# Expert sums of two tiles from PSUM on DVE, and latent scores that read the by-head buffers in place

## The diff under test

For tiles 2 and 3 ACT and POOL no longer touch the expert products: DVE reads each from PSUM, multiplies by the gate and adds to the sum in one instruction. The buffers `mq` and `mk` (the latent queries and keys regrouped by group of 8 tokens) are gone, with POOL's two instructions that wrote them: the score matmuls read the by-head buffers, in which neighbouring columns of a group lie 16 elements apart. What POOL added there (a pattern that keeps tokens apart) is now written into the by-head buffers by ACT, in place of zeros, before the DMAs bring the heads. The latent maxima go to their row straight from `mmax` by DMA, without PE's transpose and DVE's copy. The reload of x waits for two tiles' sums instead of four. The order of steps on every engine is new; in it value products stand ahead of the output projection at the end.

```diff
 ORDER = {
     "sp": """
-        stack mark stack*2 rows stack vstore ebload heads vstore heads*3 rows vrel*3 rows vrel mrow rows oback*2
-        xagain
+        stack rows stack*3 mark rows ebload heads*4 vstore*2 rows vrel*4 mrow rows oback*2 xagain
...
     "pe": """
...
-        pv ms:0b st:a pv ms:0a st:b attnT:2 pv st:b ms:0a st:b pv st:b ms:0a st:b pv st:b maxT:0 mrow:1 st:a st:b pv
-        st:a attnT:1 st:b moe:0 mst:1a pv eb:0 st:b st:a mpv:1 mpv:2 mst:0b st:a pv pv mpv:2 mpv:0 st:b mst:1a pv
-        mst:0b mpv:2 st:a mpv:2 moe:2 mpv:0 mpv:1 moe:2 moe:0 moe:1 attnT:2 moe:0 moe:1 moe:2 st:b st:a onorm:0
-        onorm:1 eb:2 st:b pv st:a st:b wo:0 wo:1 wo:2 wo:0 pv pv attnT:1
...
+        max:b st:a max:b max:a moe:0 max:b moe:1 st:a max:b pv maxT:0 max:a st:b moe:1 max:b st:a moe:0 st:b ms:1a
+        pv st:b pv st:a ms:0b pv ms:1a st:b moe:0 attnT:1 max:b st:a moe:2 ms:0b moe:2 attnT:0 moe:1 max:a max:b
+        moe:2 moe:0 mst:1a moe:0 eb:1 st:b mpv:2 pv mpv:0 mst:1a moe:0 st:b st:a mpv:1 mpv:2 mst:0b moe:2 st:a mpv:0
+        mst:1b mpv:0 maxT:0 pv pv mpv:1 mpv:2 st:a st:b moe:0 st:a pv st:b eb:1 st:a attnT:2 st:b pv st:a st:b pv
+        st:a onorm:2 st:b onorm:0 pv pv wo:1 wo:2 wo:0 wo:1 attnT:2
...
     "pool": """
-        plow*5 add*2 cTones zero*2 vones add reorder*2 plow picks add*2 ebparts add*7
+        cTones plow*6 add vones add*3 picks ebparts add*2
...
+SCALED_TILES = 2
...
-    "moe": lambda n: ("scaled_done", 2 * n + 2),
+    "moe": lambda n: ("scaled_done", 2 * n + 2) if n < 4 * SCALED_TILES else ("gated_done", 2 * (n - 4 * SCALED_TILES) + 2),
...
         def group_of(tile, i, g, rows):
 
-            return tile[quad_rows(i, rows), g, :, :].rearrange("r h t -> r (h t)")
+            return tile[quad_rows(i, rows), :, :].rearrange("r h (t g) -> r g (h t)", g=QG)[:, g, :]
...
                 if name == "mrow":
-                    sp.wait_ge(S["mm_done"], 1)
+                    sp.wait_ge(S["mmax_done"], 8)
                     for i in range(QUADS):
                         row = PART * i + DH + GT
-                        sp.dma_start(mq[row:row + 1, :, :, :].rearrange("r g h t -> r g (h t)"), mm[QG * i:QG * i + QG, :]).then_inc(mmrows, 16)
+                        sp.dma_start(mq_by_head[row:row + 1, :, :].rearrange("r h (t g) -> r (h t) g", g=QG),
+                                     mmax[:, QG * i:QG * i + QG]).then_inc(mmrows, 16)
...
                 if name == "xagain":
-                    sp.wait_ge(S["z_half"], TILES)
+                    sp.wait_ge(S["z_half"], SCALED_TILES)
...
+            def fill(k):
+
+                act.wait_ge(S["tied_done"], k + 1)
+                act.activation((mq_by_head, mk_by_head)[k][:].rearrange("p h (t g) -> p h t g", g=QG),
+                               tied[:, k, :].unsqueeze(1).unsqueeze(3).broadcast_to([P, H, GT, QG]), ACT.Copy).then_inc(S["by_head_filled"], 1)
+
             def front():
+                fill(0)
                 for i in range(2):
                     act.wait_ge(S["shift_done"], i + 1)
...
+                if name == "moe":
+                    t, j = k // 4, k % 4
+                    dve.wait_ge(S["moe_done"], k + 1)
+                    for n in range(2):
+                        e, done = 2 * j + n, 2 * (k - 4 * SCALED_TILES) + n
+                        source, scale = short(op)[:, D * n:D * n + D], combine[:, t, e:e + 1]
+                        if e == 0:
+                            dve.wait_ge(S["combine_done"], 1)
+                            dve.tensor_scalar(z[:, t, :], source, scale, None, ALU.mult).then_inc(S["gated_done"], 1)
+                        else:
+                            dve.wait_ge(S["gated_done"], done)
+                            dve.scalar_tensor_tensor(out=z[:, t, :], in0=source, scalar=scale, in1=z[:, t, :], op0=ALU.mult,
+                                                     op1=ALU.add).then_inc(S["gated_done"], 1)
...
-                if name == "reorder":
-
-                    to, source, stacked_in, done = ((mq, mq_by_head, "mstack_q", "mq_ready"), (mk, mk_by_head, "mstack_k", "mk_ready"))[k]
-                    pool.wait_ge(S[stacked_in], 16 * 8)
-                    pool.wait_ge(S["tied_done"], k + 1)
-                    pool.tensor_tensor(to[:], source[:].rearrange("p h (t g) -> p g h t", t=GT),
-                                       tied[:, k, :].unsqueeze(1).unsqueeze(1).broadcast_to([P, QG, H, GT]), ALU.add).then_inc(S[done], 1)
```

## What the kernel has to compute

```python
xn = layernorm(x)                                   # (8, 512, 256)
# latent attention: for every token, 16 heads attend to the 16 heads of the same token
q = rope-shaped heads of xn @ Wq + bq               # (B, T, 16, 16)
k, v = split((xn @ Wdown + bdown) @ Wup + bup)      # (B, T, 16, 16) each
att = softmax(einsum('bthd,btgd->bthg', q, k) / 4)
s = einsum('bthg,btgd->bthd', att, v) @ Wout + bout
# ordinary attention over 512 tokens, 16 heads, plus 8 experts, top 2 by a gate
attn_out = softmax(q2 k2^T / 4) v2
gate = softmax(xn @ W_gate + b_gate); combine = gate where among its top 2, else 0
moe_out = sum_e combine[e] * (xn @ W_experts[e] + b_experts[e])
return x + s * silu(attn_out + moe_out)
```

## The kernel as it stood

| | |
|---|---|
| median of 3 runs | 144.95 us |
| the profiled execution's own time | 144.78 us |
| span of its slowest core | 143.1 us (cores: 139.3 to 143.1) |
| granted TensorE clock by core | 0.915 (the slowest) to 0.965 |
| PE busy | 126.6 us (88%) |
| DVE busy | 90.9 us (64%) |
| ACT busy | 79.3 us (55%) |
| POOL busy | 59.1 us (41%) |
| chain that ended last | PE 71%, DVE 16%, ACT 8% |

### Its profile

One profiled execution on the slowest core, in us unless ns is written; L12 is line 12 of the kernel. 1 busy time (PEld: TensorE's weight loads), 2 busy tenths in 40 slices (PEclk: granted clock), 3 DMA queues, 4 the chain that ended last, 5 costly groups with the idle time before them and its releaser, 6 DMA issues.

```text
span 143.1 us, 2532 instructions; the slowest of 8 cores (139.3 to 143.1 us)
## 1 busy us (share of the span) xinstructions
PE 126.6 (88%) x943; PEld 74.3 (52%) x943; DVE 90.9 (64%) x159; ACT 79.3 (55%) x119; POOL 59.1 (41%) x58
## 2 busy tenths in 40 slices
PE   5999899999999677979999998899899799999930
PEld 5976466755665222532354354436455477854710
DVE  6969599899879679943594486641402330619942
ACT  3094558755262820023766846697968384589420
POOL 3227011994038970299728990000000025681050
PEclk9999999999999955555599999999999999999995
DMA  4989914400972044420343120000000000624003
GB/s 122 193 253 315 332 73 95 56 2 9 154 100 47 0 125 137 110 76 4 34 44 36 19 29 5 0 6 8 5 0 0 5 5 9 102 44 146 1 29 119
DMA packets 17794, 10.18 MB, mean 71 GB/s; under 512 B 10061, under 2 KB 15606, under 8 KB 17782
## 3 DMA queue, kind: packets, MB, share of 16 engines
q1 hardware_dynamic: 17782, 10.03, 30.8%
HBM read 5.66 MB, written 1.05 MB: 47 GB/s over the span
## 4 chain that ended last, share of the span: by engine, by line
PE 71%; DVE 16%; ACT 8%; issue 2%; DVEq 0%
PE p_work L440 26%; PE p_av L625 10%; PE p_score L487 9%; PE p_score L497 7%; DVE negmax L862 4%; DVE mmax L904 3%; PE p_work L594 3%; PE p_work L570 3%; PE p_work L583 3%; ACT stage L679 3%; PE p_work L475 3%; PE p_score L440 2%; PE p_work L631 2%; ACT x_in L652 1%; ACT stage L736 1%
## 5 line engine op out<-in xcount | busy, mean ns | idle before, releaser
L679 ACT ACTIVATE stage<-p_score 128x1024 f32<-128x1024 f32 x32 | 32.1, 1024 | 24.0 <-PE p_score L497 23.6
L862 DVE TENSOR_REDUCE negmax<-p_score 128x2 f32<-128x1024 f32 x32 | 38.0, 1221 | 9.6 <-PE p_score L487 9.5
L1084 POOL TENSOR_TENSOR acc<-acc,scaled 128x512 f32<-128x512 f32 x12 | 15.4, 1280 | 42.1 <-ACT scaled L727 41.4
L995 POOL TENSOR_TENSOR w_lo<-stage,w_hi 128x1024 fp32r<-128x1024 f32 (+3 forms) x8 | 14.3, 1798 | 16.3 <-ACT w_hi L642 16.3
L487 PE MATMUL p_score<-fk,fq 48*128 48x512 f32 x64 | 17.1, 570 | 2.3 <-DVE negmax L862 1.3
L497 PE MATMUL p_score<-fq,fk 50*128 50x512 f32 x64 | 16.3, 518 | 2.6 <-DVE negmax L862 1.3
L625 PE MATMUL p_av<-stage,v_one 128*17 128x512 f32 x128 | 18.4, 659 | 0.1
L440 PE MATMUL p_work<-w_hi,xT_hi 128*128 128x512 f32 (+1 forms) x40 | 16.7, 417 | 0.7 <-DVE parts L910 0.7
L440 PE MATMUL p_work<-w_lo,xT_hi 128*128 128x512 f32 (+1 forms) x40 | 15.4, 386 | 0.0
L440 PE MATMUL p_work<-w_hi,xT_lo 128*128 128x512 f32 (+1 forms) x40 | 15.4, 385 | 0.0
L497 PEld LDWEIGHTS p_score<-fq,fk 50*128 50x128 f32 x64 | 6.3, 197 | 14.7 <-ACT stage L679 6.5
(11 more groups left out here) (151 smaller groups left out, 216.8 us busy)
## 6 DMA issues: line engine op xcount, KB each, us to landing
stage<-in_w SPq DMA_DIRECT2D x4, 512.0 KB, 9.7
stage<-in_w SPq DMA_DIRECT2D x5, 256.0 KB, 7.8
fq<-parts SPq DMA_DIRECT2D x6, 128.0 KB, 4.4
fk<-parts SPq DMA_DIRECT2D x6, 128.0 KB, 3.9
x_in<-in_x SPq DMA_DIRECT2D x2, 256.0 KB, 3.0
v_dram<-x_in SPq DMA_DIRECT2D x4, 128.0 KB
mq_by_head<-stage SPq DMA_DIRECT2D x8, 64.0 KB, 2.9
mk_by_head<-stage SPq DMA_DIRECT2D x8, 64.0 KB, 2.7
```

The costliest lines, as they stand in the source:

```text
L679: act.activation(probs[:, j % 2, 2 * jj:2 * jj + 2, :], scores(("st", n))[:, :, :], ACT.Exp, scale=DH ** -0.5).then_inc(S["exp_done"], 1)
L862: dve.tensor_reduce(negmax[:, g % 2, first::8], scores(("max", m))[:, :, :], AX, ALU.max, negate=True).then_inc(S["max_done"], 1)
L995: pool.tensor_tensor(piece(w_lo, name), piece(stage, name), piece(w_hi, name).bitcast(F32), ALU.subtract).then_inc(w_split[name][1], 1)
L1084: pool.tensor_tensor(acc[:, t], acc[:, t], scaled[:, j % 2], ALU.add).then_inc(S["moe_added"], 1)
```

## Timing with the edit

Change in run time: +2.4%.

The changed kernel is slower: 1.024 times the time of before, with a 95% interval of 1.016 to 1.032. That is about 3.5 us more than 144.95 us (144.95 x 0.024); that it is slower is clear, that it is so by more than 2% is not. Some executions are a few per cent longer than the rest, with cores at a lower granted clock; the interval compares those without that, which took 147.8 to 149.8 us here, and with the others the median is 151.59 us. The profiled execution took 150.46 us, and its slowest core has a span of 148.7 us.

A forecast was written before the change was run, and what follows sets the result against it. TensorE was taken to set the time. Perhaps 2 us back from its slow-clock stretch and 1 us from ACT's relief with earlier value products summed to about minus 3 us: 142.0 us, range 138.3 to 146.0.

The forecast's parts named there:

- reads weights and columns 16 elements apart at half rate: Latent score matmuls: each of 256 (0.28 us) doubles, 4.5 to 9 us extra, 148 us; chance of slower 0.13.
- the stretch at slow clock: 45 to 71 us, TensorE's clock averaging 0.72 then 0.51: shortening it brings back perhaps 2 us, as DVE needs 17.7 us there.
- ACT's relief: 95 to 110 us, ACT busy 12.5 of 15: less work there, with value products before the output projection, may give 1 us.
- The 16 expert instructions on DVE: Added multiply-adds from PSUM, near 0.42 us each, 6.8 us, mostly between 95 and 120 us where DVE is mostly idle.
- ACT's two fills: Added on ACT: two 128x2048 fills, about 2 us each, the first just ahead of the normalisation, where it nearly fits.

## Afterwards

### Why the prediction was wrong

Forecast was 142.0 us and a gain of some 3 us; measured was a loss of 2.4% (1.6 to 3.2).

**The main cause is the step of 16 elements between the columns that the latent score matmuls read.** It makes each of the eight bursts of 16 matmuls take 2.10 us in place of 1.17 us, 7.5 us of TensorE in all. With the same matmuls on neighbouring columns (which are not the right ones, so the scores are others) and nothing else altered, the changed kernel took 141.48 us beside 144.84 us of the kernel before; with the wide step put alone into the kernel before, that one took 154.9 us (151.22 to 157.33). On the least disturbed cores, those with the shortest span of each profile, the step costs 7.4 us in the old order (146.7 against 139.3) and 7.5 us in the new (143.4 against 135.9).

**The step that failed** is the sum: it gave the strided read no cost at all. The prediction named "reads weights and columns 16 elements apart at half rate" as the strongest way to slower, with 4.5 to 9 us extra and 148 us, and then treated it as an unlikely case. That mechanism is what happened, at 1.8 times a burst's time where half rate would be two. That the size fell into the 4.5 to 9 us is in part luck: 256 is the number of the profile's records, two for each of 128 matmuls, and the eight bursts of 1.17 us held 9.4 us of TensorE, so that half rate would have added 9.4 us. The columns of the latent score matmuls lay side by side in the trace of before, so it had nothing from which to call a wide step free; a term of up to 9 us in a sum of minus 3 us should have ruled the range and the chances (0.13 for slower).

The Trainium skill, in "Advanced Engine Details and Errata", section "SBUF Cachelines", states that SBUF has lines of 16 bytes, that at least two hits on a line are needed to absorb the access latency, and that a new line for each access costs performance. The runs agree: fp32 columns 2 apart, two to such a line, took 1.23 us a burst, and columns 4 apart, one to a line, 2.26 us, where neighbouring ones took 1.17 us. The Trainium skill's "SBUF — State Buffer", section "Who interferes with whom", gives TensorE two independent read ports, one for moving columns and one for weights; that fits bursts of 2.02 us with the weights alone apart, 2.00 us with the columns alone apart and only 2.10 us with both.

**The rest of the sum came out near its size, partly by luck.** The prediction gave minus 3 us to everything else: some 2 us to the stretch at slow clock, 1 us to ACT's relief together with value products ahead of the output projection at the end. Without the wide step the change is worth minus 3.4 us on the least disturbed core, 135.9 us against 139.3 us. Windows of that core in the kernel before, then in the changed kernel with neighbouring columns:

```profile
core 7: us, PE busy (x) PEld busy (x) DVE busy (x) ACT busy (x) POOL busy (x), PEclk, DMA share, GB/s
...
45.00:57.00 12.00, 8.84 (x45) 3.58 (x44) 10.56 (x11) 3.99 (x4) 7.53 (x8) 0.90 0.27 77
57.00:71.00 14.00, 12.89 (x57) 6.37 (x58) 10.79 (x12) 6.87 (x11) 11.35 (x3) 0.85 0.29 60
...
sum 150.00, PE 122.35 PEld 73.64 DVE 90.86 ACT 79.25 POOL 59.07; mean PE 12.23 PEld 7.36 DVE 9.09 ACT 7.93 POOL 5.91
```

```profile
core 6: us, PE busy (x) PEld busy (x) DVE busy (x) ACT busy (x) POOL busy (x), PEclk, DMA share, GB/s
...
45.00:57.00 12.00, 10.07 (x59) 4.22 (x55) 10.19 (x12) 7.26 (x12) 1.26 (x1) 1.00 0.13 30
57.00:71.00 14.00, 12.93 (x69) 7.10 (x71) 10.49 (x11) 8.29 (x15) 5.51 (x5) 1.00 0.33 95
...
sum 150.00, PE 118.82 PEld 71.26 DVE 99.68 ACT 76.47 POOL 35.63; mean PE 11.88 PEld 7.13 DVE 9.97 ACT 7.65 POOL 3.56
```

TensorE's busy time falls by 3.5 us. The granted clock rises from 0.90 and 0.85 to 1.00 between 45 and 71 us; 12 x 0.10 + 14 x 0.15 is 3.3 us, so this part reads as a stretch at the lower clock that the new order no longer has on this core. TensorE's idle time is the same in sum (139.3 - 122.35 = 17.0 us, 135.9 - 118.8 = 17.1 us), but it has moved. In the kernel before the last matmul ends at 134.27 us, 5.0 us ahead of the end of the span:

```profile
133.64 0.63 PE L631 MATMUL p_work<-ident,stage 128*128 128x128 f32 x4 [0.81 <-ACT stage L743]
134.30 0.26 DVE L930 RECIPROCAL arec<-p_work 128x16 f32<-128x16 f32 x1 [1.79 <-PE p_work L631]
```

In the changed kernel with neighbouring columns it ends at 128.49 us, 7.4 us ahead of it, and DVE, still at work on the output projection's results, takes up what the last matmul left 1.0 us later:

```profile
127.89 0.60 PE L624 MATMUL p_work<-ident,stage 128*128 128x128 f32 x4
...
128.62 0.96 DVE L992 SCALAR_TENSOR_TENSOR scaled<-scaled,stage 128x768 f32<-128x768 f32 x1
129.49 0.25 DVE L932 RECIPROCAL arec<-p_work 128x16 f32<-128x16 f32 x1
```

So TensorE's waits ahead of its last matmul fell by 2.2 us (134.27 - 122.35 = 11.9, 128.49 - 118.82 = 9.7), and what follows that matmul grew by 2.4 us (5.0 to 5.3 us on all eight cores before, 7.1 to 7.4 us on all eight after): the end, from which a gain was hoped for, lost what the shorter waits had won. Two cores at the same mean clock, 0.954, show it without the clock's part: 140.8 us before and 139.7 us with the new order and neighbouring columns, with TensorE's busy time alike (123.4 and 123.3 us), waits of 12.3 and 9.3 us ahead of its last matmul, and 5.1 and 7.2 us behind it. No run isolated the clock, and on the slowest core of that same execution (this one of 139.7 us) it still fell to 0.64 between 45 and 57 us.

**Smaller terms.** The 16 expert instructions on DVE were put at 0.42 us and took 0.48 us, 7.7 us in all. DVE had waited 6.9 us for TensorE just before 14 of them, so they went where it was idle; no run isolated what they cost. ACT's two fills were put at 2 us each and took 1.9. Of the longer end another part is DVE's last sum before the final tanh: it took 0.42 us before and takes 1.56 us now, with POOL's last addition running beside it. On a core of the changed kernel with a mean clock of 0.992, POOL's and DVE's rows of the timeline (start, duration):

```profile
137.51 1.80 POOL L1102 TENSOR_TENSOR acc<-acc,scaled 128x768 f32<-128x768 f32 x1 [48.50 <-DVE scaled L992]
...
137.57 0.42 DVE L934 TENSOR_TENSOR x_in<-p_work,arec 128x256 f32<-128x256 f32 x1
138.03 1.56 DVE L973 TENSOR_TENSOR acc<-acc,x_in 128x256 f32<-128x256 f32 x1
139.62 0.43 DVE L984 SCALAR_TENSOR_TENSOR stage<-acc,stage 128x256 f32<-128x256 f32 x1
```

The sum that reads two SBUF operands ends 0.28 us after POOL does (139.59 and 139.31 us). The instruction just before it, which reads PSUM, is not slowed: 0.42 us. In the kernel before (its slowest core), POOL's addition was over before that sum began:

```profile
136.39 1.80 POOL L1098 TENSOR_TENSOR acc<-acc,scaled 128x768 f32<-128x768 f32 x1 [7.03 <-DVE scaled L977]
...
138.79 0.42 DVE L958 TENSOR_TENSOR acc<-acc,x_in 128x256 f32<-128x256 f32 x1
```

That is 1.1 us at the very end, and it is in the 135.9 us too (1.57 us there). The rows show it; no run moved POOL's addition away. The Trainium skill's "SBUF — State Buffer", section "SBUF: two separate sides", describes it as a lock on a port pair that GpSimd shares with DVE instructions of two SBUF inputs, held for a whole instruction; the two rows agree in that the sum ends only after POOL's addition, though the 0.28 us behind it are less than the 0.42 us of the sum by itself.

**What stays open.** Which core falls to the lower clock, and for how long, differs from core to core of one execution and from run to run: with the wide step in the kernel before, cores of one execution ranged from 0.886 to 0.965 of full clock and from 146.7 to 153.2 us. That spread makes the slowest core's time scatter and was not isolated. The 7.5 us stand on least disturbed cores of like clock (0.965 and 0.964 in the old order, 0.987 and 0.984 in the new).

### What to carry to other kernels

A rewrite by another engine that puts a matmul's operands side by side may look like pure overhead, because its engine is off the path, and still be what keeps TensorE at its rate: here two instructions of 5.5 us on POOL saved 7.5 us on TensorE. Before a regrouping is dropped, measure one burst with the new step and multiply by the number of bursts; for fp32 here a step of 2 elements in both operands was as good as free, 4 in both was not, and 16 was not in either operand alone. When a forecast's strongest rival costs more than the whole expected gain and no row of the profile excludes it, it belongs in the sum. And work that is moved ahead on one engine can stand in another's way: value products put ahead of the output projection left DVE's sums of that projection in front of the last value product, and what follows TensorE's last matmul grew from 5.0 to 7.4 us, by the rows 1.0 us of it in that wait and 1.1 us in the sum beside POOL's addition.

### What was not expected of the hardware

- Weights alone and moving columns alone each bring nearly the whole cost of a wide step (2.02 and 2.00 us a burst against 1.17), and both together only 2.10 us.
- A step of 4 fp32 elements is no better than 16: 2.26 us a burst against 2.10.
- A DVE addition of two SBUF operands, 0.42 us by itself, took 1.56 us beside a POOL addition that began 0.52 us earlier (138.03 and 137.51 us).
